# Two spectral layers: six slots in place of five for the first layer's coefficients

## The edit

The ring has six slots, 18 to 23, and 18 channels stay in SBUF; 14 are loaded twice. Units 0 to 5 are issued together, units 6 and 7 when units 0 and 1 are mixed. A unit of the first six is still loaded in eight transfers of 16 rows (every second row, 8 KB each), units 6 and 7 in four transfers of 32 rows. DVE turns unit 5 ahead of the first products and units 6 and 7 behind products 1 and 3. The second layer's weights now wait for the mixing of unit 5, not of unit 4 (the wait is for 2 * NR).

```diff
-NS, NR = 24, 5
+NS, NR = 24, 6
...
-RING = [RING0 + n for n in (0, 1, 2, 3, 4, 0, 1, 2)]
+RING = [RING0 + n for n in (0, 1, 2, 3, 4, 5, 0, 1)]
...
+        def w0_parts(u):
+
+            return 2 if u < HEAD else 1
+
         def load_w0(eng, u):
             src, first = (coeff_re, coeff_im)[u % 2], 2 * (u // 2)
-            row = xres[:].ap[0][0]
-            for n in range(2):
+            row, step = xres[:].ap[0][0], w0_parts(u)
+            for n in range(step):
                 for q in (0, 2, 1, 3):
                     dst = bass.AP(tensor=xres[:].tensor, offset=row * (32 * q + n) + W_WIDTH * RING[u],
-                                  ap=[[2 * row, 16], [1, W_WIDTH]])
+                                  ap=[[step * row, 32 // step], [1, W_WIDTH]])
                     part = bass.AP(tensor=src.tensor, offset=src.offset + n * K0 * K0 * C + freq(q, first) * K0 * C,
-                                   ap=[[2 * K0 * K0 * C, 16], [1, W_WIDTH]])
+                                   ap=[[step * K0 * K0 * C, 32 // step], [1, W_WIDTH]])
                     eng.dma_start(dst, part).then_inc(s_w0[u], 16)
...
                 elif slot < NS - 2:
-                    sp.wait_ge(s_mix, 2 * (NR + slot - RING0 + 1))
+                    sp.wait_ge(s_mix, 2 * (max(n for n in range(NU) if RING[n] == slot) + 1))
...
-                dve.wait_ge(s_w0[u], 8 * 16)
+                dve.wait_ge(s_w0[u], 4 * w0_parts(u) * 16)
...
             turn_w0(4)
+            turn_w0(5)
             for b in range(NB):
                 turn_products(b)
...
-                if b % 2 and b < 6:
-                    turn_w0(5 + b // 2)
+                if b in (1, 3):
+                    turn_w0(6 + b // 2)
```

## The computation

```python
# x: (8, 32, 512, 512) float32; coeff_real, coeff_imag: (32, 32, 32, 32), indices r, i, j, c
def layer0(x):
    Wc = einsum('or,rijc->oijc', proj, coeff_real) + 1j * einsum('or,rijc->oijc', proj, coeff_imag)
    x_ft = rfftn(x, axes=(-2, -1))
    modes = einsum('bcij,oijc->boij', x_ft[:, :, :32, :32], Wc)
    return irfftn(modes at [:32, :32], zero elsewhere, s=(512, 512))

def layer1(x):       # 12 x 12 modes at the low and at the high row frequencies, weights w1 and w2
    ...
x = x + layer0(group_norm(x))
x = x + layer1(group_norm(x))
```

## The kernel as it stood

| what | before |
|---|---|
| time, median of 2 runs | 301.16 us (300.75 to 301.57) |
| the profiled execution: its time, span of the slowest core | 301.28 us, 299.2 us |
| spans of the eight cores | 294.8 to 299.2 us |
| granted TensorE clock, share of full speed, by core | 0.910 to 0.928 |
| PE, DVE, ACT, POOL busy | 239.2, 173.0, 100.4, 19.6 us |
| HBM read, written | 59.76 MB, 33.55 MB |
| chain that ended last | DMA 25%, DVE 18%, PE 16%, issue 16%, SPq 15% |

### Profiler output for the unedited kernel

How to read it: one execution, slowest core, us unless ns; L and a number is a source line. 1 busy time by engine, 2 the same in 40 slices (tenths; PEclk the granted TensorE clock), 3 DMA queues, 4 the chain that set the end, 5 groups by cost and what they waited for, 6 DMA issues and landing times.

```text
span 299.2 us, 3864 instructions; the slowest of 8 cores (294.8 to 299.2 us)
## 1 busy us (share of the span) xinstructions
PE 239.2 (80%) x1396; PEld 124.2 (42%) x1396; DVE 173.0 (58%) x272; ACT 100.4 (34%) x211; POOL 19.6 (7%) x43
## 2 busy tenths in 40 slices
PE   0459979997999989995888999999996999992000
PEld 0113434443534438753463555455454454551000
DVE  0324333543334465963533899999996799996000
ACT  1334745764467623766242112112111021120000
POOL 0000000000000001887000000000000000000000
PEclk9989979997999999599779999999997799999555
DMA  7999999999999999878999999999999999999993
GB/s 189 318 332 355 333 349 344 341 334 350 346 335 329 314 272 309 253 185 193 203 241 368 335 370 213 353 349 329 321 321 382 361 353 337 355 350 354 356 347 128
DMA packets 14402, 93.56 MB, mean 313 GB/s; under 512 B 2480, under 2 KB 2608, under 8 KB 3760
## 3 DMA queue, kind: packets, MB, share of 16 engines
q1 hardware_dynamic: 9488, 59.77, 64.2%
q10 hardware_dynamic: 4896, 33.56, 32.0%
HBM read 59.76 MB, written 33.55 MB: 312 GB/s over the span
## 4 chain that ended last, share of the span: by engine, by line
DMA 25%; DVE 18%; PE 16%; issue 16%; SPq 15%; ACT 1%; ACTq 1%; DVEq 0%
DMA xres<-in_x_dram 23%; DVE xres L1016 14%; SPq L419 11%; SPq L403 3%; PE pa L468 2%; DVE gs L1008 2%; DMA xres<-n_L_conv_coeff_real_dram 2%; PE m L557 1%; PE pa L525 1%; PE pb L661 1%; PE m L675 1%; PE pb L622 1%; PE pb L509 1%; PE pb L583 1%; PE t L675 1%
## 5 line engine op out<-in xcount | busy, mean ns | idle before, releaser
L468 PE MATMUL pa<-xres,const 128*64 128x512 f32 x256 | 68.6, 662 | 20.2 <-DMA xres<-in_x_dram 20.2
L894 DVE SCALAR_TENSOR_TENSOR junk_d<-xres 128x1024 bf16<-128x1024 f32 x34 | 41.7, 1225 | 70.4 <-DMA xres<-in_x_dram 69.7
L741 ACT ACTIVATE gs<-pb 128x512 fp32r<-128x512 f32 x32 | 19.4, 605 | 88.4 <-PE m L676 28.3
L468 PEld LDWEIGHTS pa<-xres,const 128*64 128x64 f32 x256 | 17.7, 146 | 47.2 <-issue 45.2
L661 PE MATMUL pb<-spec,zall 112*32 112x512 f32 x256 | 36.6, 645 | 0.7 <-issue 0.7
L750 ACT ACTIVATE junk_a<-xres 128x1024 bf16<-128x1024 f32 x30 | 31.6, 1054 | 6.2 <-DMA xres<-in_x_dram 5.7
L1016 DVE TENSOR_TENSOR xres<-t,xres 128x512 f32<-128x512 f32 x42 | 27.0, 683 | 1.2 <-PE t L676 0.9
L1016 DVE TENSOR_TENSOR xres<-m,xres 128x512 f32<-128x512 f32 x42 | 27.0, 683 | 0.5 <-PE m L676 0.2
L1016 DVE TENSOR_TENSOR xres<-pa,xres 128x512 f32<-128x512 f32 x40 | 25.7, 684 | 2.1 <-PE pa L676 1.8
L1008 DVE TENSOR_TENSOR gs<-pb,gs 64x512 fp32r<-64x512 f32 x32 | 22.2, 695 | 5.3 <-ACT gs L741 4.4
L946 DVE STREAM_TRANSPOSE xres<-xres 128x1024 f32<-128x1024 f32 x16 | 18.8, 1218 | 10.1 <-DMA xres<-n_L_conv_coeff_real_dram 7.1
(11 more groups left out here) (127 smaller groups left out, 210.5 us busy)
## 6 DMA issues: line engine op xcount, KB each, us to landing
xres<-in_x_dram SPq DMA_DIRECT2D x43, 1024.0 KB, 32.2
out_dram<-xres ACTq DMA_DIRECT2D x29, 1024.0 KB, 27.2
xres<-n_L_conv_coeff_real_dram SPq DMA_DIRECT2D x32, 128.0 KB, 13.7
xres<-n_L_conv_coeff_imag_dram SPq DMA_DIRECT2D x32, 128.0 KB, 8.4
out_dram<-xres ACTq DMA_DIRECT2D x4, 512.0 KB, 9.4
xres<-in_L_conv_w_real_dram SPq DMA_DIRECT2D x2, 576.0 KB, 7.7
xres<-in_L_conv_w_imag_dram SPq DMA_DIRECT2D x2, 576.0 KB, 12.0
xres<-in_x_dram SPq DMA_DIRECT2D x2, 512.0 KB, 33.8
```

The source lines that it names most:

```text
L468: return nc.tensor.matmul(fa[s % 2][64 * i:64 * i + 64, :], con("row_dft", 64 * j, 64), xres[:, at:at + W], start=(j == 0), stop=(j == NJ ...
L741: return nc.scalar.activation(dst, src, ACT.Copy, scale=scale)
L894: nc.vector.scalar_tensor_tensor(junk_d[:, :].bitcast(BF16), xs, 1.0, xs, ALU.mult, ALU.mult, accum_out=sq[:, col:col + 1]).then_inc(s_sqd, 1)
```

## Forecast, written ahead of the run

It took the DMA transfers (gain 2.5 us and up) and VectorE's path to the second layer (6.7 us) as bounds and chose 4.8 us between them: 301.2 - 4.8 = 296.4 us, 8 times in 10 within 292.5 to 300.5 us.

## Measured

The edit cost 1.7% of the run time.

| | kernel before | changed kernel |
|---|---|---|
| time, median | 300.04 us (299.12 to 302.99, 10 runs) | 305.68 us (303.53 to 307.11, 11 runs) |
| ratio, 95% interval | | 1.0172 (1.0137 to 1.0206) |
| the profiled execution: time, slowest core, mean of the eight | 301.28, 299.2, 296.6 us | 305.16, 303.1, 298.3 us |
| spans of the cores, profiled | 294.8 to 299.2 us | 294.0 to 303.1 us |
| HBM read | 59.76 MB | 60.81 MB |

The change costs 1.7%, by the ratio about 5.2 us. The ratios, their intervals and the comparisons over many executions use executions in the faster of two states (in the slower one the cores of a die show a lower granted clock and end later), and a trace taken in the slower state is not used.

What follows compares the result with a forecast made beforehand.

Steps and rivals of the forecast that it cites:

- an earlier second layer: Path to the second layer: starts 6.7 us earlier, and its work then keeps its length.
- what the filled gap gives back: DMA transfers from about 120 us: about 20 us times 95 GB/s, 1.9 MB or 5.5 us, somewhat more behind 140 us.
- VectorE's 6.7 us: VectorE's turning of first-layer coefficients: last turn ends near 140.5 us, not 147.2, taking 6.7 us off the second layer's path.
- The added channel's price: Transfers from 200 us on: one more channel read, 1.05 MB, costs 3.0 us at 344 GB/s.
- the gap was due to the issue and not to slow short transfers: Units 5 to 7 on SyncE: with eight issues, not twenty-four, behind the first mixing, unit 7 is issued ten us earlier.
- The issue of 32 rows: SyncE's queue: estimated 0.6 to 0.9 us for each such issue, so unit 7 is issued by about 132 us.
- The rival that I named: Few-row transfers slow themselves; gap fills nothing, extra channel's 3.0 us stays: 304.2 us; no chance of its own given.

## Afterwards

### Why the prediction was wrong

**The measured outcome and its cause.** I forecast 4.8 us less, 296.4 us, from a filled gap in the transfers and an earlier second layer, less the price of one more channel to read. The kernel became slower, by 1.72% (1.37 to 2.06%), about 5.2 us. Its end is set in the main by the transfers, and of these there are 1.05 MB more, while the stretch in which the queues had room before the change was not filled but moved. Between 120 and 134 us a core moves 277 GB/s in place of 240, between 134 and 146 us 153 in place of 203, and by 165 us only 0.09 MB more than before. With the added load cut to 4 of 128 rows the changed kernel took 302.83 us and not 305.68; with the second layer's weights in slots that are free early, so that they are issued at 133.58 us and not 141.03, it took 301.76 us; with both, on another chip, it was level with the kernel before (1.0004, 0.9971 to 1.0037).

**The step that failed: what the filled gap gives back.** I priced the time from about 120 us on, in which the DMA engines moved 184 to 225 GB/s, at 1.9 MB or 5.5 us "and somewhat more", once the coefficients' transfers were issued faster. I had looked only at these transfers themselves. They did come earlier, even more than forecast: the last unit was issued by 129.0 us, forecast 132, and not 141.5. But the queue is in order, and the next transfer in it waits for unit 5, where it waited for unit 4 before the change: the wait is written as 2 * NR, and NR went from 5 to 6, because units 4 and 5 now lie where the weights go. Before the change that wait was hidden behind the slow issues; now it was the one that counted, and the weights went out at 141.03 us, against 141.56. Nothing was gained but 0.09 MB, 0.3 us. The price was also too high in itself: with the hole closed by the slots that are free early, the gain was 1.11 MB or 3.2 us over the kernel before. The DMA engines' share was then 1.05 from 134 to 146 us, and yet they moved 249 GB/s on the slowest core; in the changed kernel it was 276 GB/s at a share of 1.03 from 120 to 134 us. I had counted on 95 GB/s more for 20 us; the most that any kernel gained over the kernel before, in the mean of the eight cores, was 37 GB/s from 120 to 134 us and 48 GB/s from 134 to 146 us.

**The second step that failed: VectorE's 6.7 us.** I had forecast that VectorE's last turn of coefficients ends 6.7 us earlier, near 140.5 us, and that all of this comes off the path to the second layer. It started at 140.7 us, 5.3 us earlier than before, and so ended at 141.9. The path to the second layer did not shorten with it: the last mixing was 1.1 us earlier, the second layer's output on the mean of the cores 0.4 us (163.68 against 164.09). The turn of unit 5 stood ahead of the first products on an engine that works in order, so these came 3.2 us later (133.59 and not 130.39 us), and with them the mixing of unit 4 and the wait of the weights. With the products put first, unit 4 was mixed at 133.32 us and not 135.87, the weights went out at 136.90 us, and the kernel took 302.37 us. I had also counted an earlier second layer as a gain by itself. It does not decide here: with the slots free early the second layer's output began 0.9 us later and the kernel was 3.9 us faster, with the products first 1.6 us later and 3.3 us faster.

**How the transfers reach the end.** VectorE's output stage, from its first subtraction of the second layer's output to its last addition, takes 104.5 to 104.6 us on the cores on which it waits least, in each of the kernels that were traced. In the mean of the eight cores it took 105.8 us before, 107.8 us in the changed kernel (111.0 on the slowest core), 106.1 with the slots free early and 105.0 with the products first. In all of them VectorE's last result then comes 26.2 to 27.0 us ahead of the end (means of the eight), and only stores are left. The longer stage is waiting, and the changed kernel's slowest core shows one such wait: ScalarE's issue of a store, 0.34 us for most of the stores before it, took 3.84 us, ScalarE's next instruction stood behind it, and VectorE waited 3.4 us for that one. That the issue is held up by the transfers queued ahead of it is my reading; the trace names no cause.

```profile
217.98 3.84 ACTq L819 DMA_DIRECT2D out_dram<-xres  x1
221.92 0.60 ACT L745 ACTIVATE gs<-pb 128x512 fp32r<-128x512 f32 x1 [6.11 <-issue]
222.55 0.69 DVE L1013 TENSOR_TENSOR gs<-pb,gs 64x512 fp32r<-64x512 f32 x1 [3.41 <-ACT gs L745]
```

With the stage at 104.7 us in the kernel before with four transfers for units 5 to 7, next to no such wait is left; there an earlier start may count by itself; no run tried it.

**What was right.** The added channel's price, 3.0 us: cut away, 2.9 us came back. That the gap was due to the issue and not to slow short transfers: in the kernel before, transfers of 16 rows passed at 305 GB/s from 110 to 120 us, when they stood queued, and with four transfers for units 5 to 7 that kernel took 298.70 us, 0.6% less by the medians and 1.0% (0.0 to 2.0%) by the ratio, and moved 0.88 MB more by 165 us. The issue of 32 rows I had taken at 0.6 to 0.9 us, which was too much; it took 0.43 us (1.72 us for four). The rival that I named, that the short transfers are slow in themselves, so that the gap fills nothing and the extra channel's 3.0 us stay, gave 304.2 us. That this lies near the measured time is luck: the gap did fill nothing, but through a wait that scales with the ring.

**The rate.** From 200 to 240 us the DMA engines move 343 GB/s on the slowest core before and 349 after, at a share of 1.0, and 350 GB/s is the price of a byte in all of these sums. The Trainium skill, "DMA: Bandwidth & Descriptors", section Specifications, gives a limit of about 358 GB/s for the HBM traffic of one core; the trace agrees, with 343 to 349 GB/s in this stretch of 40 us. In a single slice of 7.6 us the page of the changed kernel has 411 GB/s, so it does not hold for each short stretch.

**What stays open.** The sum, (1.05 - 0.09) MB at 350 GB/s, explains 2.7 us of about 5.2. For the changed kernel with free slots it gives -0.2 us against a measured +1.3 us, with products first -0.1 against +2.1, with the load cut away +1.1 against +2.3. With the load cut and the slots free it is -0.6 against +0.1. All kernels with six slots thus end 0.7 to 2.5 us later than their bytes say; the one with five slots seems not to (-2.5 against -3.1 us by the ratio, -1.9 by the medians), but the interval of its ratio, 0.1 to 6.1 us, leaves room for either. The bytes are those of one execution each, and the traced pair of the kernel before and the changed one is 3.9 us apart, not 5.2. One channel fewer stays in SBUF, so that the later loads meet the stores in another order; that was not tried by itself. That the cores drift further apart explains little of it: over all executions, the slowest core ends 3.4 us behind the mean of the eight in the kernel before and 3.7 us in the changed one, while this mean itself rises by 4.5 us, from 295.1 to 299.6 us (on the second chip by 4.3 us, from 299.8 to 304.1 us).

### What to carry to other kernels

Where the transfers set the end, price a change by bytes and by the stretches in which the queue is empty, and ask of each gap that is to be filled what stands next in the same queue and what it waits for. A constant such as the size of a ring can sit in other waits as well: read each of them for what it will now wait for. On an engine that works in order, an instruction whose data come late is best not put ahead of one that others wait for. And a full share of the DMA engines is not a full rate: price a gap by a rate that such transfers have reached in such a stretch.

### What the runs showed of the hardware

A transfer of 16 rows of 8 KB takes SyncE 0.63 us to issue (5.01 us for eight at the least), one of 32 rows 0.43 us: twice the rows, and less time. (The 16 rows go to every second partition and the 32 to each, so that the count and the stride changed together; no run parts them.) Eight issues, 5.0 to 5.9 us, are longer than the 3.0 us in which their 1.05 MB pass at 350 GB/s. The Trainium skill, "DMA: Bandwidth & Descriptors", section "Issuing engines are not separate DMA queues", says that the time to initiate a transfer is usually small beside the transfer; in this case it was not, and the measurement decides.

In the profiled execution of the changed kernel the cores finish further apart than before. These are stretches of core 3, which ended at 294.1 us, to be set beside 135 GB/s in the first of them on core 2, which ended at 303.1 us:

```profile
134.00:146.00 12.00, 9.34 (x117) 5.07 (x116) 6.26 (x10) 9.79 (x30) 6.30 (x14) 1.00 0.74 183
...
182.00:200.00 18.00, 17.71 (x88) 9.81 (x88) 17.69 (x29) 3.19 (x6) 0.00 (x0) 1.00 1.00 340
```

and core 2 in the later stretch:

```profile
182.00:200.00 18.00, 17.67 (x93) 9.35 (x92) 17.66 (x29) 3.64 (x6) 0.00 (x0) 1.00 1.02 283
```

Core 3 issued its weights 1.6 us earlier than core 2 (139.42 against 141.03 us). From 182 to 200 us it moves 340 GB/s and core 2 moves 283, both at a share of 1.0; cores 4 and 5 stand at 292 and 355. In the kernel before all eight lie between 319 and 340 in this stretch. The share of busy time does not show that a core gets less than another; only the rate does.

What one core gets, its neighbour lacks. From 165 to 200 us the cores of the changed kernel move between 308 and 356 GB/s, but the sums of cores 0 and 1, 2 and 3, 4 and 5, 6 and 7 are 657, 664, 670 and 665. The spans say the same over 90 executions of these kernels: taken against the mean of its execution, the span of a core is shorter where that of its partner is longer (correlations of -0.61, -0.51, -0.55 and -0.40 in these four pairs), while any two cores of different pairs lie between -0.24 and +0.13. The Trainium skill, "HBM Reference", section "Specifications (TRN2)", says that two cores share a domain's bandwidth; the traces agree, with such a sharing in these four pairs. No run changed what one core of a pair does to see the other answer, so that it is the HBM which they share, and not something else, is not shown by itself.
